# Score chunks, scores, masks and projections as four matmuls of 32 stationary columns

**Profiler page.** One profiled execution on the slowest core, in us unless ns is written; L12 is line 12 of the kernel. 1 busy time (PEld: TensorE's weight loads), 2 busy tenths in 40 slices (PEclk: granted clock), 3 DMA queues, 4 the chain that ended last, 5 costly groups with the idle time before them and its releaser, 6 DMA issues. The chain is left out here.

```text
span 1379.1 us, 20692 instructions
## 1 busy us (share of the span) xinstructions
PE 1050.1 (76%) x7856; PEld 597.6 (43%) x7856; DVE 788.5 (57%) x2238; ACT 564.5 (41%) x1017; POOL 334.0 (24%) x194
## 2 busy tenths in 40 slices
PE   2696969989889899799899889935998898702700
PEld 0385834434433444434344434423566665602600
DVE  2382745686665777665767688114566654520277
ACT  0220034456344555254564355712665554401122
POOL 1341001750104620216600110012011000048174
PEclk7798989999999999999999999976999999755955
DMA  4939791029270067150174500016012100072544
GB/s 141 322 138 263 147 129 32 1 95 109 30 141 2 1 139 93 54 91 1 70 110 54 91 23 3 2 57 201 16 30 91 49 1 0 1 151 96 179 116 122
DMA packets 95363, 117.01 MB, mean 85 GB/s; under 512 B 11727, under 2 KB 73000, under 8 KB 95137
## 3 DMA queue, kind: packets, MB, share of 16 engines
q1 hardware_dynamic: 85760, 103.32, 34.0%
q0 software_dynamic: 3072, 6.07, 1.5%
q10 hardware_dynamic: 6432, 6.30, 1.5%
HBM read 81.92 MB, written 35.68 MB: 85 GB/s over the span
## 5 line engine op out<-in xcount | busy, mean ns | idle before, releaser
L855 ACT ACTIVATE pt<-st_ps 128x1024 f32<-128x1024 f32 (+3 forms) x384 | 294.8, 809 | 246.5 <-PE st_ps L669 237.7
L949 DVE CUSTOM_DVE_ANT_0 junk<-bank_ps,tri 128x128 bf16<-128x128 f32 (+3 forms) x512 | 246.8, 488 | 141.1 <-PE bank_ps L645 131.0
L645 PE MATMUL bank_ps<-ks,qs 96*128 96x512 bf16 (+3 forms) x768 | 256.6, 341 | 51.2 <-DVE mp L953 25.3
L953 DVE TENSOR_REDUCE mp<-bank_ps 128x1 f32<-128x512 f32 x256 | 176.6, 690 | 82.8 <-PE bank_ps L645 74.9
L669 PE MATMUL st_ps<-qs,ks 99*128 99x512 bf16 (+3 forms) x768 | 201.0, 329 | 0.9 <-ACT pt L855 0.7
L685 PE MATMUL o_ps<-pt,vp 128*17 128x256 f32 (+3 forms) x3072 | 193.6, 337 | 0.1
L645 PEld LDWEIGHTS bank_ps<-ks,qs 96*128 96x128 bf16 x768 | 80.9, 105 | 197.7 <-issue 64.6
L667 PE MATMUL st_ps<-after,ident 128*128 128x128 bf16 x512 | 103.7, 224 | 12.9 <-ACT pt L855 11.7
L669 PEld LDWEIGHTS st_ps<-qs,ks 99*128 99x128 bf16 x768 | 74.9, 100 | 41.2 <-ACT pt L855 2.6
L685 PEld LDWEIGHTS o_ps<-pt,vp 128*17 128x17 f32 x3072 | 54.4, 96 | 82.1 <-issue 48.1
L667 PEld LDWEIGHTS st_ps<-after,ident 128*128 128x128 bf16 x512 | 50.2, 100 | 36.3 <-ACT pt L855 20.8
(11 more groups left out here) (211 smaller groups left out, 1758.6 us busy)
## 6 DMA issues: line engine op xcount, KB each, us to landing
qk_scratch<-part SPq DMA_DIRECT2D x16, 768.0 KB, 3.8
qs<-qk_scratch SPq DMA_DIRECT2D x96, 128.0 KB, 9.5
ks<-qk_scratch SPq DMA_DIRECT2D x96, 128.0 KB, 9.8
xn<-in_x SPq DMA_DIRECT2D x6, 1024.0 KB, 6.5
pt<-in_w_t SPq DMA_DIRECT2D x5, 1024.0 KB, 14.6
xb<-in_x SPq DMA_DIRECT2D x4, 1024.0 KB, 10.2
x<-xn SPq DMA_DIRECT2D x4, 1024.0 KB, 5.4
b_x<-x SPq DMA_DIRECT2D x32, 128.0 KB, 2.9
```

The costliest lines, as they stand in the source:

```text
L645: nc.tensor.matmul(bank_ps[:, r.turns[chunk] % 2, 0:keys], qs[g][0:SROWS, j, qt * P:(qt + 1) * P], ks[g][0:SROWS, j, k0:k0 + keys], start= ...
L855: nc.scalar.activation(pt[:, s % PT_BUFS, 2 * h:2 * h + 2, off:HALF], st_ps[:, h, :, off:HALF], ACT.Exp, scale=DH ** -0.5).then_inc(exp_do ...
L949: ins = nc.vector.tensor_tensor_reduce(out=junk[:, turn % 2, 0:keys], in0=bank_ps[:, turn % 2, 0:keys], in1=tri[:, HALF - keys:HALF], scal ...
L953: ins = nc.vector.tensor_reduce(mp[:, row, 1:2], bank_ps[:, turn % 2, 0:keys], AX.X, ALU.max)
```

**Old kernel.**

| what | value |
|---|---|
| median of three runs | 1384.7 us (1381.62 to 1389.24) |
| the profiled execution's own time | 1380.85 us |
| its span in the trace | 1379.1 us |
| TensorE matmuls | 7856, busy 1050.1 us (76%) |
| TensorE weight loads | 7856, busy 597.6 us (43%) |
| VectorE | busy 788.5 us (57%) |
| ScalarE | busy 564.5 us (41%) |
| mean granted TensorE clock | 0.886 of full speed |
| score chunks, line 645 | 768 matmuls, busy 256.6 us, 341 ns each |
| scores, line 669 | 768 matmuls, busy 201.0 us, 329 ns each |
| masks, line 667 | 512 matmuls, busy 103.7 us, 224 ns each |
| value products, line 685 | 3072 matmuls, busy 193.6 us, 337 ns each |

**Computes.**

```python
q = rope(heads(x @ W_q.T + b_q))
k = rope(heads(x @ W_k.T + b_k))
v = heads(x @ W_v.T + b_v)
scores = jnp.einsum('bhtd,bhsd->bhts', q, k)
causal = jnp.tril(jnp.ones((t, t), dtype=bool))
mask = jnp.where(causal, 0.0, -jnp.inf)
probs = jax.nn.softmax((scores + mask) / jnp.sqrt(jnp.float32(dh)), axis=-1)
out = jnp.einsum('bhts,bhsd->bhtd', probs, v)
```

**Modification.** Each of the named matmuls with 128 stationary columns is given out as four with 32 stationary columns, each writing 32 of the 128 output partitions, all with the same moving operand. The value products, the transposes, the folds and the output products stay as they are.

```diff
+COLUMNS = 32
...
+            def in_columns(out, lhs_t, rhs, start, stop):
+
+                for i in range(P // COLUMNS):
+                    part = slice(COLUMNS * i, COLUMNS * (i + 1))
+                    last = nc.tensor.matmul(out[part], lhs_t[:, part], rhs, start=start, stop=stop, skip_group_check=True)
+                return last
...
-                        last = nc.tensor.matmul(bank, wqk[:, k, s * P:(s + 1) * P], ht[:, k, half * HALF:(half + 1) * HALF],
-                                                start=(k == 0), stop=(k == KC - 1))
+                        last = in_columns(bank, wqk[:, k, s * P:(s + 1) * P], ht[:, k, half * HALF:(half + 1) * HALF],
+                                          k == 0, k == KC - 1)
...
-                            last = nc.tensor.matmul(bank[:, (t % 2) * D:(t % 2 + 1) * D],
-                                                    ht[:, k, t * P:(t + 1) * P], wv[:, k, :],
-                                                    start=(k == 0), stop=(k == KC - 1))
+                            last = in_columns(bank[:, (t % 2) * D:(t % 2 + 1) * D], ht[:, k, t * P:(t + 1) * P], wv[:, k, :],
+                                              k == 0, k == KC - 1)
...
-                nc.tensor.matmul(bank_ps[:, r.turns[chunk] % 2, 0:keys], qs[g][0:SROWS, j, qt * P:(qt + 1) * P],
-                                 ks[g][0:SROWS, j, k0:k0 + keys], start=True, stop=True).then_inc(bank_for_dve, 1)
+                in_columns(bank_ps[:, r.turns[chunk] % 2, 0:keys], qs[g][0:SROWS, j, qt * P:(qt + 1) * P],
+                           ks[g][0:SROWS, j, k0:k0 + keys], True, True).then_inc(bank_for_dve, 1)
...
-                        nc.tensor.matmul(st_ps[:, h, i, off:off + P], ident16[:], after16[:],
-                                         start=True, stop=False, skip_group_check=True)
-                    last = nc.tensor.matmul(st_ps[:, h, i, off:HALF],
-                                            ks[g][0:SROWS + MROWS, j, kb * P:(kb + 1) * P],
-                                            qs[g][0:SROWS + MROWS, j, qh * HALF + off:(qh + 1) * HALF],
-                                            start=not diagonal, stop=True, skip_group_check=diagonal)
+                        in_columns(st_ps[:, h, i, off:off + P], ident16[:], after16[:], True, False)
+                    last = in_columns(st_ps[:, h, i, off:HALF], ks[g][0:SROWS + MROWS, j, kb * P:(kb + 1) * P],
+                                      qs[g][0:SROWS + MROWS, j, qh * HALF + off:(qh + 1) * HALF], not diagonal, True)
```

**Forecast.** TensorE was taken to bound the kernel where the change acts. Turns save 88 us, masks cost 9, leaving 79, of which 60% is kept: 1384.7 - 47 + 3 (chunks among the folds) = 1340.7 us; predicted 1340, range 1303 to 1376.

**After the run.** The kernel now needs 5.7% more time.

The changed kernel took 1464.78 us (median of four runs, 1462.2 to 1467.56), the kernel before 1386.69 us in the same comparison: a ratio of 1.0568, 95% interval 1.0528 to 1.0609. It is 78 us slower; 1340 us had been forecast. The profiled execution has a span of 1465.8 us, before it was 1379.1 us.

A forecast was written before the change was run, and what follows sets the result against it.

The forecast's parts named there:

- 79 us of TensorE time saved in the rounds: In the rounds: the TensorE time left from 88 us of removed turns after 9 us for the masks' added pairs.
- 60% of it kept: In the rounds: 60% of 79 us becomes shorter time, 47 us, since VectorE, 70% busy, must free two banks.
- 3 us lost in the first stretch: Among the folds: 64 chunks now turn twice each, where the weights' transfers set the pace; 3 us slower.
- the 9 us for masks: Over 512 masks: three more load and matmul pairs each, 0.077 us instead of 0.06 per mask, 9 us added.
- the rival of 40 ns per pair: Masks and 128-column scores: pairs no faster than every 40 ns, 0.16 us each; about 1395 us; slower given 0.11.
- The assumption that four narrow parts stream at once: In the split matmuls: the four parts stream at once, as value products do; no separate size given.
- 47 us were expected: In the rounds: 47 us of shorter time, 60% of the 79 us of TensorE time left.
- 88 had been put down for turns: In the rounds: four turns per step, 0.47 us, in 180 steps with chunks and 12 without; 88 us of TensorE time.

**Why the prediction was wrong.**

The forecast was 1340 us. It was made up of 79 us of TensorE time saved in the rounds by removing turns (the extra time that TensorE takes when a matmul with 128 stationary columns and one with 17 follow each other), 60% of it kept, and 3 us lost in the first stretch, ahead of the rounds, where 64 score chunks alternate with matmuls that fold the experts' weights (fold pieces). The measured time was 1464.8 us, 78 us slower than before. Below, "narrow" is a matmul given out as four of 32 columns, "wide" one of 128.

**Main cause: the first stretch lost its clock.** The step that failed is the 3 us for this stretch; it cost 65 us of span. The prediction took the transfers of the weights to set the pace there and left the clock out of the sum. TensorE comes out of a wait for transfers at 0.50 of full speed (1.2 GHz). Wide chunks and wide folds in alternation brought it to 1.00 by 134 us; with narrow chunks and wide folds the engine ran at 0.50 to the end of the stretch, busy nearly all the time, and the first value product came at 259 us instead of 194. With only these 64 chunks narrow and all else as before, the kernel took 1439.1 us against 1383.4; with only them wide again, the changed kernel took 1413.0 us. A 384-key chunk and its fold piece took 0.74 us before the change at full clock, 1.41 at half clock, and 1.82 after it, narrow and at half clock. So of 1.08 us more, 0.67 are the clock and 0.41 the turns at the low clock. If the other pairs divide alike, that is an estimated 40 us of the 65 for the clock and 25 for the turns.

What in the mixture keeps the clock low is only narrowed down. Narrow matmuls as such don't: with chunks and folds all narrow the clock was at 1.00 from 136 us and the kernel took 1410.6 us (a single run). Turns aren't the only way either: 19 us of wide fold pieces back to back, without any turn, left it at 0.50. Of the forms of work tried there, wide chunks with wide folds and narrow with narrow raised it; folds alone and narrow chunks with wide folds did not. Whether the second mixture fails by its turns alone wasn't isolated, and why the clock stays low is open.

**Second cause: pauses for instructions.** The prediction had priced the added load and matmul pairs by how fast the engine hands them out, and that price was too high: a mask of four took 0.06 us, not 0.077, so the 9 us for masks were not there, and the rival of 40 ns per pair was far off. It had left out that the added instructions must be brought in, by a DMA queue beside the data's. With 34516 instructions instead of 20692, TensorE stood still in the rounds for 37 us in ten pauses of up to 8.1 us, for 31.5 us of them with the DMA share at 0.79 or more. With the query and key transfers cut to 1/64 of their bytes (and wide chunks in the first stretch) the pauses fell from 45.7 to 6.4 us and the time from 1413.0 to 1359.8 us, while the same cut left the kernel before at 1377.7 us. That late instructions are what is missing is inferred from this, from the doubled bytes of the instruction queue (1.02 to 1.90 MB), and from its packets: in all 28 pauses of over 0.8 us in the rounds of the changed kernel (10), of that with wide chunks in the first stretch (15) and of that with small transfers (3), TensorE resumed 1.2 to 2.0 us after a packet had landed, though packets came only every 7 to 8 us. Why a packet is late where the DMA engines are not full wasn't followed.

**The gain was there, but smaller.** A turn cost what had been read: eight value products with the turn behind them went from 0.56 to 0.44 us, a 512-key chunk from 0.32 to 0.21. The assumption that four narrow parts stream at once held as well. The Trainium skill, in "TensorEngine Tiling (Array Packing)", Key Properties, says that changing the tiling mode drains TensorE, and that different tiles can load weights and multiply in parallel; both agree with these rows. But 47 us were expected and 18 measured, with small transfers in both kernels. The term that was mis-sized is the 79 us of saved TensorE time: its busy time in the rounds fell by 37 us (628.0 to 590.9), at an average clock of 0.95 instead of 0.97. Read from the start of each matmul to the start of the next, idle time taken off, chunks and value products took 51 us less, where 88 had been put down for turns. One reason is the count: four turns in each of 180 steps make 720 alone, but the trace before has only 649 changes between value products and other matmuls in the rounds, and 43 of these are against transposes, which the change left as they were. The scores took 6 us more, and the output products and the transposes of outputs and maxima, left as they were and now beside narrow chunks, 10 us more (58.5 instead of 48.4). Of the 37 us, 20 came out as a shorter span of the rounds: 6 went into the pauses that were left, 2 into small waits and 9 into waits for VectorE's maxima, which rose from 30.9 us in total to 39.8, since chunks now come sooner than it frees their banks. (The rounds lie from 193.8 to 895.3 us in the kernel before, not from 200 to 850 as the prediction has it; its sum doesn't hang on that.)

**Where the time went.** Span: 65 us in the first stretch, 19 in the rounds (37 of pauses, less 18 that are left over as the gain of the narrow matmuls), 2 behind them; 86.7 together, 78 in the medians.

**What to carry to other kernels.**

A kernel that alternates wide and narrow matmuls pays at each change, so make a whole stretch one or the other; a partial conversion moves the turns to a new place, here between narrow chunks and wide folds. Before changing matmuls behind a wait for data, look at the granted clock there: if the engine comes out at half speed, ask whether the new mixture still gets it back. In this kernel that stretch lost 65 us, an estimated 40 of them by the clock, against 18 us won by removing turns in the rounds. Splitting matmuls multiplies instructions, and where these are brought in beside large transfers, the engine can stand still with nothing to wait for in the program. A long idle time with "issue" as releaser that ends shortly after a packet of the instruction queue has landed is the sign, and most of it lay under a full DMA share here.

**What the runs showed of the hardware that was not expected.**

- A TensorE that is busy all the time can stay at 0.50 of full speed: 110 us long with 108.33 us busy, when score chunks in four parts of 32 columns alternated with float32 fold pieces of 128; and 19 us long with fold pieces alone, which ran at 1.00 for 40 us (74 to 114 us) where they got the engine at that clock.
- TensorE can stand still for want of instructions: up to 8.11 us at a DMA share of 1.07, ended 1.7 us after a 16 KB packet of the instruction queue had landed, and followed by a stretch at a clock of 0.51. That the packets are late is inferred from 28 such endings out of 28 and from the fall of the pauses from 45.7 to 6.4 us with smaller data transfers.
- Four bfloat16 matmuls of 32 columns with the same moving operand cost the engine no more than one of 128: 0.21 us for 512 elements, 0.06 us for 128, at full clock and with the weight loads hidden.
